# A recommendation tower on one core: Gram matmuls of two samples each, and a second wait of GpSimd within a batch of gathers

## The edit

A Gram matmul now takes two samples: 64 weight columns and 68 columns of the right side, of which two 32x34 blocks are used. `V` holds each pair as ones, or the dense row, at both ends and 64 columns between. A quarter's Gram is split in two halves (k = 0 into `b_z`, k = 1 into `b_mix`), with `mix_features` and `norms` between them in TensorE's order, and `transposes` first. ScalarE copies the used blocks with four activations per half, eight per quarter for one. The two extra rows of a sample now come out by a pair of accumulating matmuls instead of one transpose. On VectorE the norms go ahead of `add_bias`, `variance` goes behind `normalize`, and the shuffle of a tile goes in four parts instead of two. GpSimd waits in the middle of each batch of gathers until TensorE has transposed the batch before.

```diff
+PAIRED = 2 * GRAM
+SLOTS = GRAM + 2
...
-        V = [sb(f"V{h}", [P, 2, 4, 4, NQ, GRAM]) for h in range(2)]
-        zs = [sb(f"zs{h}", [P, GRAM, NJ]) for h in range(2)]
+        V = [sb(f"V{h}", [P, 4, 2, 4, 2, PAIRED]) for h in range(2)]
+        zs = [sb(f"zs{h}", [P, SLOTS, NJ]) for h in range(2)]
...
                     after(pool, gw_done, 4 * t + b - 1)
                     for f in features(b):
+                        if f == features(b)[len(features(b)) // 2]:
+                            after(pool, emb_transposed, 4 * t + b)
                         pool.indirect_dma_start(out=emb[t % 2][:, f, :], out_offset=None, in_=tables[f],
...
                 after(pe, mixed_copied, 4 * t + c)
+                after(pe, zs_copied, 2 * (4 * t + c - 1))
...
-            def gram(t, c):
+            def gram(t, c, k):
...
-                after(pe, zs_copied, 4 * t + c)
-                for j in range(8):
-                    for q in range(NQ):
-                        v = V[t % 2][:, j % 2, c, j // 2, q, :]
-                        last = nc.tensor.matmul(b_z[32 * q:32 * q + 32, GRAM * j:GRAM * (j + 1)], v[:, 0:NP], v, start=True, stop=True)
+                if k == 0:
+                    after(pe, zs_copied, 2 * (4 * t + c) - 1)
+                else:
+                    pe.wait_ge(mixed_copied, min(4 * t + c + 2, 4 * T))
+                for j in range(4):
+                    for q in range(2):
+                        v = V[t % 2][:, c, j % 2, 2 * k + j // 2, q, :]
+                        last = nc.tensor.matmul([b_z, b_mix][k][64 * q:64 * q + 64, PAIRED * j:PAIRED * (j + 1)], v[:, 2:2 + 2 * NP], v,
+                                                start=True, stop=True, tile_position=(0, 64 * q))
                 last.then_inc(gram_done, 1)
...
-                nc.tensor.transpose(b_x[0:64, 0:P], zb[:, ZB_X:ZB_X + 2 * NP], ident[:, :], tile_position=(0, 0))
+                for k in range(2):
+                    nc.tensor.matmul(b_x[0:64, 0:P], zb[:, ZB_X + 64 * k:ZB_X + 64 * (k + 1)], ident[:, :], start=(k == 0), stop=(k == 1),
+                                     tile_position=(0, 0))
...
+                if ab:
+                    transposes(*ab)
+                if cc:
+                    gram(*cc, 0)
                 if bc:
                     mix_features(*bc)
                 if ab:
-                    transposes(*ab)
+                    norms(*ab)
                 if cc:
-                    gram(*cc)
+                    gram(*cc, 1)
                 if bc:
                     project(*bc)
                 if (t := tile(h, INTERACT_NORM)) is not None:
                     interact_back(t)
-                if ab:
-                    norms(*ab)
...
-                nc.scalar.activation(zs[t % 2][:, :, 8 * c:8 * c + 8].rearrange("p c j -> p j c"),
-                                     b_z[:, 0:8 * GRAM].rearrange("p (j c) -> p j c", c=GRAM), ACT.Copy).then_inc(zs_copied, 1)
+                for q in range(NQ):
+                    r, slot = slice(32 * q, 32 * q + 32), 2 * (q % 2)
+                    first = GRAM * (q % 2)
+                    last = nc.scalar.activation(
+                        zs[t % 2][r, slot:slot + GRAM, 8 * c + 4 * k:8 * c + 4 * k + 4].rearrange("p c j -> p j c"),
+                        [b_z, b_mix][k][r, 0:4 * PAIRED].rearrange("p (j c) -> p j c", c=PAIRED)[:, :, first:first + GRAM], ACT.Copy)
+                last.then_inc(zs_copied, 1)
...
-                if bc:
-                    add_bias(*bc)
-
                 if ab:
                     norms(*ab)
                     if ab[1] % 2:
                         bound_n(ab[0], ab[1] // 2)
                 if bc:
-                    variance(*bc)
+                    add_bias(*bc)
 
                 if ab and ab[1] % 2:
                     normalize(ab[0], ab[1] // 2)
+                if (t := tile(h, SHUFFLE)) is not None:
+                    shuffle(t, 3)
                 if (t := tile(h, PAIRS)) is not None:
                     by_sample(t, 1)
                 if bc:
+                    variance(*bc)
                     scale(*bc)
```

More of the change, by code:

```diff
@@ L115, in tower @@
         rstd_y = [sb(f"rstd_y{h}", [P, 32]) for h in range(2)]
-        V = [sb(f"V{h}", [P, 2, 4, 4, NQ, GRAM]) for h in range(2)]
-        zs = [sb(f"zs{h}", [P, GRAM, NJ]) for h in range(2)]
-        zb = sb("zb", [P, ZB_X + 2 * NP])
+        V = [sb(f"V{h}", [P, 4, 2, 4, 2, PAIRED]) for h in range(2)]
+        zs = [sb(f"zs{h}", [P, SLOTS, NJ]) for h in range(2)]
+        zb = sb("zb", [P, ZB_X + 4 * NP])
         zt = sb("zt", [P, RC, P])
@@ L324, in mix_features @@
                 if c == 0:
-                    pe.wait_ge(byn_ready, 2 * (t + 1))
+                    pe.wait_ge(byn_ready, 4 * (t + 1))
                 after(pe, mixed_copied, 4 * t + c)
+                after(pe, zs_copied, 2 * (4 * t + c - 1))
                 for m in range(4):
@@ L518, in square_y, with copy_zs @@
                 nc.scalar.activation(sq[:, :, :, :], yb[c % 2][:, :, :, :], ACT.Square, scale=NP ** -0.5).then_inc(y_squared, 1)
-            def copy_zs(t, c):
-                act.wait_ge(gram_done, 4 * t + c + 1)
-                if c == 0:
+            def copy_zs(t, c, k):
+                act.wait_ge(gram_done, 2 * (4 * t + c) + k + 1)
+                if c == 0 and k == 0:
                     after(act, zb_ready, 3 * (t - 1))
-                nc.scalar.activation(zs[t % 2][:, :, 8 * c:8 * c + 8].rearrange("p c j -> p j c"),
-                                     b_z[:, 0:8 * GRAM].rearrange("p (j c) -> p j c", c=GRAM), ACT.Copy).then_inc(zs_copied, 1)
+                for q in range(NQ):
[5 more added lines that the diff above has]
+                last.then_inc(zs_copied, 1)
             def copy_dt(t):
@@ L539, in copy_x @@
                 act.wait_ge(xt_done, t + 1)
-                after(act, gram_done, 4 * (t - 1))
+                after(act, gram_done, 8 * (t - 1))
                 after(act, zt_done, 2 * (t - 1))
@@ L544, in copy_x @@
                 src = b_x[:, 3 * P:4 * P]
-                nc.scalar.activation(V[t % 2][:, :, :, :, :, NP].rearrange("e h c m q -> e q (c m) h"),
-                                     src.rearrange("e (q a h) -> e q a h", q=NQ, h=2), ACT.Identity, scale=gd[:, 0:1], bias=bd[:, 0:1]
-                                     ).then_inc(x_copied, 1)
+                for q in range(NQ):
+                    last = nc.scalar.activation(V[t % 2][:, :, :, :, q // 2, 2 * (NP + 1) * (q % 2)].rearrange("e c h m -> e c m h"),
+                                                src[:, 32 * q:32 * q + 32].rearrange("e (c m h) -> e c m h", m=4, h=2),
+                                                ACT.Identity, scale=gd[:, 0:1], bias=bd[:, 0:1])
+                last.then_inc(x_copied, 1)
                 nc.scalar.activation(xt[t % 2][:, :], src, ACT.Identity, scale=gd[:, 0:1], bias=bd[:, 0:1]).then_inc(x_copied, 1)
@@ L586, in _ @@
                     copy_x(t)
+                if ab:
+                    copy_embt(*ab)
                 if bc:
                     copy_mixed(*bc)
-                if ab:
-                    copy_embt(*ab)
                 if (t := tile(h, DENSE_NORM)) is not None:
@@ L595, in _ @@
                 if cc:
-                    copy_zs(*cc)
+                    copy_zs(*cc, 0)
                 if (t := tile(h, DENSE_NORM)) is not None:
@@ L600, in _ @@
                     scale_o(t)
+                if cc:
+                    copy_zs(*cc, 1)
                 if (t := tile(h, DENSE)) is not None:
@@ L604, in _ @@
                     copy_z(t)
-                if bc:
-                    square_y(*bc)
                 if ab and ab[1] % 2:
@@ L609, in _ @@
                 if bc:
+                    square_y(*bc)
                     deviation_y(*bc)
@@ L666, in prepare @@
                 nc.vector.memset(w3p[:, :, :], 0.0)
-                nc.vector.memset(V[0][:, :, :, :, :, NP + 1], 1.0)
+                nc.vector.memset(V[0][:, :, :, :, :, 1:PAIRED:2 * (NP + 1)].rearrange("e a b c d x -> e (a b c d) x"), 1.0)
+                for z_sb in zs:
+                    for q in range(NQ):
+                        slot = GRAM * (1 - q % 2)
+                        nc.vector.memset(z_sb[32 * q:32 * q + 32, slot:slot + 2, :], 0.0)
             def prepare_mlp():
@@ L719, in fold_sums @@
                                       gsi[:, :].unsqueeze(1).broadcast_to([P, 2, NP])).then_inc(wsq_ready, 1)
-                nc.vector.memset(V[1][:, :, :, :, :, NP + 1], 1.0)
+                nc.vector.memset(V[1][:, :, :, :, :, 1:PAIRED:2 * (NP + 1)].rearrange("e a b c d x -> e (a b c d) x"), 1.0)
             def prepare_gain():
@@ L760, in normalize @@
                 dve.wait_ge(rstdn_done, 2 * t + k + 1)
-                after(dve, byn_ready, 2 * t)
+                after(dve, byn_ready, 4 * t)
                 nc.vector.tensor_tensor(nrm[:, :, f0:f0 + n].rearrange("p d n -> p n d"), emb[t % 2][:, f0:f0 + n, :],
```

(20 more changed lines are left out.)

## The computation

```python
x = layer_norm(dense_t @ Wd.T, gd, bd)
y = layer_norm(jnp.einsum('bnd,ed->bne', sparse_t, Ws), gs, bs)
y = jnp.einsum('bne,pn->bep', y, Wsi)
y = layer_norm(y, gsi, bsi)
y = jnp.swapaxes(y, 1, 2)
T = jnp.concatenate([x[:, None, :], y], axis=1)
Z = jnp.einsum('bnd,bmd->bnm', T, T)
Zflat = Z[:, TRIL_I, TRIL_J]
out = layer_norm(Zflat @ Wl.T, gl, bl)
...
h = jnp.concatenate([z, r_dense_t], axis=1)
h = jnp.maximum(h @ W_top1 + b_top1, 0.0)
h = jnp.maximum(h @ W_top2 + b_top2, 0.0)
y = h @ W_top3
```

## The kernel as it stood

| | |
|---|---|
| time, median of 3 (lowest to highest) | 937.04 us (934.22 to 937.28) |
| profiled execution: time, span | 935.29 us, 933.5 us |
| TensorE busy (matmuls) / weight loads | 673.9 us (72%) / 490.9 us (53%), 6955 of each |
| VectorE / ScalarE / GpSimd busy | 526.4 us (56%) / 293.8 us (31%) / 432.6 us (46%) |
| chain that ended last | TensorE 65%, issue 23%, VectorE 7%, ScalarE 2% |
| mean granted clock of TensorE | 0.824 of full speed |

### Profiler output for the unedited kernel

How to read it: one execution, slowest core, us unless ns; L and a number is a source line. 1 busy time by engine, 2 the same in 40 slices (tenths; PEclk the granted TensorE clock), 3 DMA queues, 4 the chain that set the end, 5 groups by cost and what they waited for, 6 DMA issues and landing times.

```text
span 933.5 us, 17269 instructions
## 1 busy us (share of the span) xinstructions
PE 673.9 (72%) x6955; PEld 490.9 (53%) x6955; DVE 526.4 (56%) x769; ACT 293.8 (31%) x666; POOL 432.6 (46%) x422
## 2 busy tenths in 40 slices
PE   2546567787687777768777776777778787768787
PEld 1534445555555455555545555564656565455565
DVE  2786765545575554557555365655545565556650
ACT  0312223232333333233223333333333333333432
POOL 6775544544644454464454446444444644540000
PEclk9997767777887888788788788978777877898899
DMA  6110100100000000101000010000101000000000
GB/s 174 27 31 17 26 15 18 22 15 22 20 21 17 18 21 17 23 19 21 15 20 21 15 25 20 22 15 19 21 16 22 20 13 17 17 16 6 1 3 0
DMA packets 22607, 20.20 MB, mean 22 GB/s; under 512 B 12016, under 2 KB 14720, under 8 KB 22528
## 3 DMA queue, kind: packets, MB, share of 16 engines
q0 software_dynamic: 13312, 13.66, 7.5%
q1 hardware_dynamic: 8400, 4.33, 1.8%
q10 hardware_dynamic: 816, 1.11, 0.4%
HBM read 19.07 MB, written 0.01 MB: 20 GB/s over the span
## 4 chain that ended last, share of the span: by engine, by line
PE 65%; issue 23%; DVE 7%; ACT 2%; SPq 1%; another core or an unknown queue 1%; DMA 1%; DVEq 0%; ACTq 0%
PE b_z L353 11%; PE b_y L341 11%; PE b_a L320 9%; PE b_l L412 9%; PE b_l L396 7%; PE b_mix L329 6%; PE b_l L419 4%; PE b_a L311 2%; SPq L207 1%; PE b_l L383 1%; PE b_l L403 1%; PE b_l L427 1%; DMA w<-in_W_top 1%; DVE byn L770 1%
## 5 line engine op out<-in xcount | busy, mean ns | idle before, releaser
L254 POOL DMA_INDIRECT emb<-in_tbl,idx x416 | 431.9, 1038 | 409.7 <-PE b_a L320 288.4
L775 DVE TENSOR_TENSOR yb<-b_y,bias_y 128x1024 f32<-128x1024 f32 x64 | 78.3, 1224 | 307.0 <-PE b_y L341 300.3
L353 PE MATMUL b_z<-V 128*32 128x34 f32 x4096 | 107.7, 210 | 176.1 <-issue 159.8
L353 PEld LDWEIGHTS b_z<-V 128*32 128x32 f32 x4096 | 74.9, 116 | 212.7 <-issue 200.0
L320 PEld LDWEIGHTS b_a<-gram_w,embt 128*128 128x128 f32 x416 | 85.7, 301 | 73.3 <-issue 72.3
L341 PE MATMUL b_y<-mixed,projw 64*128 64x512 f32 x256 | 120.3, 976 | 0.5 <-issue 0.4
L524 ACT ACTIVATE zs<-b_z 128x272 f32<-128x272 f32 x64 | 40.5, 632 | 207.6 <-PE b_z L353 191.5
L320 PE MATMUL b_a<-gram_w,embt 128*128 128x128 f32 x416 | 100.9, 411 | 6.2 <-issue 4.9
L518 ACT ACTIVATE sq<-yb 128x1024 f32<-128x1024 f32 x64 | 67.6, 1056 | 102.8 <-DVE yb L775 102.8
L782 DVE TENSOR_REDUCE var_y<-sq 128x32 f32<-128x1024 f32 x64 | 77.6, 1213 | 6.2 <-ACT sq L518 6.2
L790 DVE TENSOR_TENSOR V<-yb,rstd_y 128x1024 f32<-128x1024 f32 x64 | 78.5, 1226 | 2.2
(11 more groups left out here) (131 smaller groups left out, 716.6 us busy)
## 6 DMA issues: line engine op xcount, KB each, us to landing
emb<-in_tbl,idx POOLq DMA_INDIRECT x416
dense<-in_r_dense_t SPq DMA_DIRECT2D x16, 128.0 KB
V<-in_L_rec_Wl ACTq DMA_DIRECT2D x1, 1056.0 KB
w<-in_W_top SPq DMA_DIRECT2D x2, 512.0 KB
w<-in_W_top SPq DMA_DIRECT2D x1, 768.0 KB
out_y<-y_sb SPq DMA_DIRECT2D x16, 0.5 KB
idx<-in_ids SPq DMA_DIRECT2D x1, 195.0 KB
wd<-in_L_rec_Wd SPq DMA_DIRECT2D x1, 128.0 KB
```

Source lines behind the costliest of these rows:

```text
L254: pool.indirect_dma_start(out=emb[t % 2][:, f, :], out_offset=None, in_=tables[f], in_offset=bass.IndirectOffsetOnAxis(ap=idx[:, t, f:f + ...
L353: last = nc.tensor.matmul(b_z[32 * q:32 * q + 32, GRAM * j:GRAM * (j + 1)], v[:, 0:NP], v, start=True, stop=True)
L775: nc.vector.tensor_tensor(yb[c % 2][:, :, :, :].rearrange("e h s p -> e (h s) p"), b_y[:, :, :].rearrange("e h (s p) -> e (h s) p", p=NP), ...
```

## Expected

TensorE's order of work sets the step; the next limit is the loop through VectorE, 11.7 us, plus 0.3 for gaps and 0.7 for start and drain: 12.7 x 64 = 813 us. Predicted 815 us, 8 in 10 between 772 and 868.

## On the chip

Slower: a run takes 1.4% more time than it did.

The changed kernel takes 946.3 us (median of 10, 943.33 to 955.81) where the kernel before takes 934.15 us: 1.0145 times as long, 95% interval 1.0109 to 1.0182. It is slower by about 1.5%. The forecast was 815 us. The execution of the changed kernel that was profiled, 954.84 us, is among its longer ones.

A forecast was written before the change was run, and what follows sets the result against it.

The forecast's parts named there:

- GpSimd's added wait leaves its gathers room: GpSimd's wait in the middle of a batch of gathers: claimed to leave the gathers room, with no time charged for it.
- the gaps in the Gram: TensorE idle before Gram matmuls, 176.1 us, read as instruction supply falling behind; each half of 32 should take about 0.6 us.
- the loop through VectorE: Projection, bias, square, variance, scale, Gram as next limit: 7.8 us plus mixing 1.1, norms 1.6, half Grams 1.2, making 11.7 us.
- start and drain: Start and end of the kernel: an estimate of 0.7 us added to each of 64 steps.
- The copies: ScalarE's eight small copies for one: an estimate of 2 to 2.5 us more per step, mostly where it is idle.
- The strongest way to slower: Gram gaps belong to time, stay whole, and about 0.4 us of added copies per step delays the square: about 960 us.

## Review

### Why the prediction was wrong

It said 815 us, faster with 92%; the time was 946.3 us, 1.45% slower than before.

**The step that failed outright: "GpSimd's added wait leaves its gathers room".** I took GpSimd's wait in the middle of a batch as free. It is the main cause of the outcome: with this wait alone taken out, the changed kernel takes 876.09 us, 0.9357 of the kernel before, and with it 1.0145 of it, so the wait costs about 70 us. It does so by where it puts the gathers. Without it they begin behind the norms, and GpSimd stands still under most of the next quarter's norms and second Gram half. With it the second half of a batch begins behind the transposes and runs on through norms, Gram half and projection, and in about every second quarter the first half of the next batch follows without a pause. TensorE's records go on without a pause meanwhile; what is late is the signal that the projection is done. I call the time from the end of the projection's record to the start of the bias on VectorE, which waits for it, the lag. In the changed kernel the lag is 1.0 to 6.0 us in exactly those 26 of 64 quarters in which GpSimd issues gathers back to back over the last 3.6 us before the projection's end (a length picked afterwards to sort them); in the 38 others, where GpSimd pauses within that stretch, it is 0.1 us or less. The sum is 95 us with the wait and 7.5 us without it. The longest ones, about 6 us, end 1.5 us behind the last of a run of seven gathers. The projection feeds the chain bias, square, variance, scale, Gram, and TensorE waits at its end (183.0 us in front of the Gram with the wait, 99.1 us without), so most of a lag is paid in time: from the projection's start to the end of the scale 8.78 us pass on the mean with the wait and 7.64 us without, and 64 times that difference is about 73 us.

On this the Trainium skill, in Perfetto Trace Analysis, section Tensor Engine Instruction (MATMUL, LD_WEIGHTS), says that the reported end of a matmul is an estimate and that the semaphore is pushed later, once PSUM has acknowledged the write. The traces agree that the two differ: in the changed kernel the projection's semaphore event stands 0.03 us behind the end of its record at the median, and up to 5.98 us behind it in the late quarters.

**The step that was half right: the gaps in the Gram.** I read the gaps between the Gram matmuls as the supply of many tiny instructions, to be cured by halving their number. They did go: each half Gram now is one run of 0.69 or about 1.2 us without a gap, where 123.6 us of gaps lay inside the runs of 64 before. But a long run does not make gaps by itself: with the gathers of 14 of 16 tiles left out, the kernel before issues the same 64 instructions per quarter with 0.4 us of gaps inside the runs, and takes 727.66 us instead of 935.0. Nor do gathers by themselves: in the changed kernel they cover over half of the first Gram half in 44 of 64 quarters, and no run of 16 stalls; in the kernel before no run stalls ahead of its 29th matmul. So the gaps were the price of gathers under a long run of small matmuls, and the gathers were missing from my reading. Short runs were spared the gaps, but not the late signals, which go with the gathers too. That both have one cause is argued from this and not shown.

My reading also took all 176.1 us in front of the Gram matmuls as gaps; 51.4 us of it were waits for the scaled rows, which halving could not cure.

**The step that held: the loop through VectorE.** I put the new limit of a quarter at 11.7 us, with 0.3 us for gaps that stay. Without the wait the Gram starts run from 78.1 to 848.8 us, (848.8 - 78.1) / 63 = 12.2 us a quarter; with the wait but without most gathers it is 11.5 us, and with the wait and all gathers 13.3 us, where the kernel before needs 13.1 us. Within it two terms missed in opposite directions, which is luck: mixing, at 1.1 us, took 100.0 / 64 = 1.6 us, and the norms, at 1.6 us, took 77.8 / 64 = 1.2 us. Mixing now stands behind the wait for the scaled rows, and a record of it takes 355 ns on the mean instead of 283. The same limit shows what the change costs: with the gathers out of the way the kernel before needs 9.9 us a quarter, since mixing and norms there do not stand between the scale and the next projection. In that state the change makes the kernel 111 us slower (838.62 against 727.66 us); how much of this is the new order and how much ScalarE's added copies was not separated.

**A term that was mis-sized: start and drain.** I gave them 0.7 us a step, 45 us, from no row. Outside the 63 Gram periods the kernel before spends 933.5 - 63 x 13.1 = about 108 us, one quarter of 12 to 13 us included, and the changed one without the wait as much. So the term was short by about 50 us, and the quarter by 0.2 us, 13 us in all: that is why even without the wait the time was 876 us and not 815. With the wait the first Gram comes 7 us later still (84.9 against 78.1 us).

**The copies.** I expected ScalarE's eight copies for one to fall mostly into its idle time. That was too kind by about 32 us: with two copies per quarter instead of eight, and the wait kept, the kernel took 913.85 us.

**The strongest way to slower** that I named, gaps that stay whole, was not what happened: the gaps went, and as long a wait took their place one engine further on.

What stays open: the mechanism by which a run of gathers holds back TensorE's signals. The runs show that it takes gathers and that their position decides; what they share with TensorE (a path, a queue, or the recording of the profile itself) was not separated. That the wait alone does the kernel before no harm (0.9962 of its time) fits with where the late signals fall there, on the Gram's signal to ScalarE (98 us in all) more than on the projection's (17 us), but that this is the reason is argued and not shown.

### What to carry to other kernels

A wait on a queue that is "off the path" still chooses what its transfers run under: before adding one, mark in the timeline which run of the critical engine the moved transfers will cover. When an engine's idle time has no releaser, leave out the suspect traffic once before putting the gaps down to instruction count: here the same 64 instructions ran with 0.4 us of gaps instead of 123.6. And take start and drain from the first and last start of a stage, not from the span divided by the steps.

### What the runs showed of the hardware

Two things go with GpSimd's gathers here: gaps inside a run of Gram matmuls (kernel before), and lags, the time by which the signal of a finished projection comes late (changed kernel). Both come in steps of about 0.71 us. In the kernel before, the timeline of one Gram, with the gathers beside it:

```profile
525.36 0.95 POOL L254 DMA_INDIRECT emb<-in_tbl,idx  x1 [0.31 <-issue]
526.04 0.23 PE L353 MATMUL b_z<-V 128*32 128x34 f32 x2 [0.99 <-issue]
526.61 0.95 POOL L254 DMA_INDIRECT emb<-in_tbl,idx  x1 [0.30 <-issue]
526.75 0.19 PE L353 MATMUL b_z<-V 128*32 128x34 f32 x1 [0.47 <-issue]
527.46 0.27 PE L353 MATMUL b_z<-V 128*32 128x34 f32 x4 [0.52 <-issue]
527.87 0.94 POOL L254 DMA_INDIRECT emb<-in_tbl,idx  x1 [0.30 <-issue]
528.88 0.28 PE L353 MATMUL b_z<-V 128*32 128x34 f32 x4 [1.16 <-issue]
```

The matmuls start at 526.04, 526.75, 527.46 and 528.88: distances of 0.71, 0.71 and 1.42 us, while a gather is issued every 1.25 us. Over the whole kernel, all 152 distances between successive restarts within a Gram are 0.68 to 0.83 us (122) or 1.40 to 1.44 us (30). The shorter lags of the changed kernel are 1.0, 1.7 and 2.4 us, again 0.7 us apart; those of 4.0 to 6.0 us show no such steps. And the gathers, which move little (13.66 MB, 15 GB/s over the span), cost the kernel before 207 of its 935 us without any engine's row naming them.

In the stretches below TensorE's granted clock is low right behind such idle time, and this is part of the price. The windows view of three stretches (start and end, us; busy us and instructions of TensorE's matmuls and weight loads, VectorE, ScalarE and GpSimd; then the granted clock, the DMA share and GB/s), the projection before, the projection after, and mixing after:

```profile
530.83:532.91 2.08, 2.08 (x8) 0.57 (x5) 0.00 (x0) 0.64 (x1) 0.00 (x0) 0.50 0.00 0
...
528.83:529.96 1.13, 1.13 (x9) 0.37 (x5) 1.06 (x3) 0.71 (x2) 0.82 (x2) 1.00 0.14 29
...
542.96:545.04 2.08, 2.08 (x11) 2.08 (x10) 2.04 (x4) 0.00 (x0) 0.00 (x0) 0.50 0.00 0
```

In the kernel before the projection comes right behind a Gram in which TensorE was busy for 1.93 of 6.23 us, and runs at 0.50, the level of 1.2 GHz; in the changed kernel, behind a Gram half without gaps, it runs at 1.00, the level of 2.4 GHz, and takes 1.13 us. There the low clock has moved to mixing, which stands behind a wait of 6.52 us for the scaled rows and the first Gram half.
